# A GCN and attention kernel whose engines work by pairs of slots instead of single slots

**Trace summary.** How to read it: one execution, slowest core, us unless ns; L and a number is a source line. 1 busy time by engine, 2 the same in 40 slices (tenths; PEclk the granted TensorE clock), 3 DMA queues, 4 the chain that set the end, 5 groups by cost and what they waited for, 6 DMA issues and landing times.

```text
span 1259.2 us, 30352 instructions
## 1 busy us (share of the span) xinstructions
PE 1180.9 (94%) x10706; PEld 999.8 (79%) x10706; DVE 938.1 (75%) x2607; ACT 796.4 (63%) x1764; POOL 330.4 (26%) x906
## 2 busy tenths in 40 slices
PE   7789999999999999999999999999999999999987
PEld 5668887888788888887888788887887888888865
DVE  3547777777777777778777777787777777777786
ACT  3256666666666666666666666666676666666676
POOL 3103132231322323132231322323122231322131
PEclk9989999999999999999999999999999999999999
DMA  5290937729185490936729186490946729275480
GB/s 180 39 186 23 160 74 120 132 45 163 55 137 108 67 182 21 156 81 111 142 40 163 53 139 113 64 184 14 159 86 95 158 34 159 61 119 85 58 145 18
DMA packets 91589, 130.02 MB, mean 103 GB/s; under 512 B 7336, under 2 KB 42288, under 8 KB 91440
## 3 DMA queue, kind: packets, MB, share of 16 engines
q1 hardware_dynamic: 91440, 128.09, 57.8%
HBM read 44.18 MB, written 8.39 MB: 42 GB/s over the span
## 4 chain that ended last, share of the span: by engine, by line
PE 80%; DVE 10%; issue 3%; ACT 3%; DMA 3%; SPq 0%; POOL 0%; DVEq 0%; POOLq 0%; ACTq 0%
PE job L372 40%; PE turn L495 14%; PE ctx_ps L519 10%; PE score L479 8%; PE ctx_ps L537 4%; PE ctx_ps L523 2%; DVE masked L685 2%; PE job L451 1%; DVE xn L861 1%; DMA q_stack<-q_l 1%; DVE hids_l L808 1%; PE job L418 1%; ACT hid L600 1%; DMA mask<-in_adj 1%; DVE stats L843 1%
## 5 line engine op out<-in xcount | busy, mean ns | idle before, releaser
L585 ACT ACTIVATE probs<-masked,shift 128x512 f32<-128x512 f32 x512 | 367.2, 717 | 75.9 <-POOL shift L919 75.8
L685 DVE CUSTOM_DVE_ANT_0 masked<-score,mask 128x512 f32<-128x512 f32 x512 | 349.8, 684 | 11.2 <-PE score L479 7.8
L919 POOL TENSOR_SCALAR shift<-rowmax 128x1 f32<-128x1 f32 x512 | 109.6, 215 | 773.8 <-DVE rowmax L685 765.6
L495 PE MATMUL turn<-ident,probs 128*128 128x128 f32 x2048 | 307.6, 273 | 0.9 <-DVE probsT L698 0.6
L571 ACT ACTIVATE probsT<-turn 128x512 f32<-128x512 f32 x384 | 228.9, 596 | 122.2 <-PE turn L495 118.5
L495 PEld LDWEIGHTS turn<-ident,probs 128*128 128x128 f32 x2048 | 254.4, 140 | 51.4 <-issue 2.2
L479 PE MATMUL score<-k_stack,q_stack 128*128 128x512 f32 x512 | 216.9, 424 | 9.2 <-DMA q_stack<-q_l 5.9
L827 DVE TENSOR_TENSOR prod_l<-job,prod_h 128x512 fp32r<-128x512 f32 x96 | 66.4, 691 | 116.8 <-ACT prod_h L610 116.8
L519 PE MATMUL ctx_ps<-probsT,v_use 128*32 128x128 f32 x4096 | 138.4, 276 | 0.7 <-ACT probsT L571 0.7
L610 ACT ACTIVATE prod_h<-job 128x512 fp32r<-128x512 f32 x96 | 57.4, 598 | 120.9 <-PE job L372 120.9
L519 PEld LDWEIGHTS ctx_ps<-probsT,v_use 128*32 128x32 f32 x4096 | 104.0, 109 | 22.2 <-issue 18.6
(11 more groups left out here) (102 smaller groups left out, 2419.0 us busy)
## 6 DMA issues: line engine op xcount, KB each, us to landing
adj_in<-in_adj SPq DMA_DIRECT2D x16, 1024.0 KB, 6.0
mask<-in_adj SPq DMA_DIRECT2D x64, 256.0 KB, 7.5
k_stack<-k_h SPq DMA_DIRECT2D x64, 256.0 KB, 5.6
k_stack<-k_l SPq DMA_DIRECT2D x64, 256.0 KB, 8.3
q_stack<-q_h SPq DMA_DIRECT2D x64, 256.0 KB, 9.8
q_stack<-q_l SPq DMA_DIRECT2D x64, 256.0 KB, 11.3
x_in<-in_x SPq DMA_DIRECT2D x16, 512.0 KB, 8.0
v_use<-v_new SPq DMA_DIRECT2D x32, 256.0 KB, 5.7
```

What stands on the lines that cost most here:

```text
L495: last = pe.transpose(turn_ps[k % 2][:, c * P:(c + 1) * P], probs[:, k % 4, c * P:(c + 1) * P], ident[:])
L585: act.activation(probs[:, k % 4, :], masked[:, k % MASKED, :], ACT.Exp, bias=shift[:, h:h + 1], scale=SCORE_SCALE, accum_out=rowsum[:, ste ...
L685: dve.tensor_tensor_reduce(masked[:, i % MASKED, :], score_ps[i % 2][:], mask[:, t, :], 1.0, float(np.finfo(np.float32).min), ALU.mult, AL ...
L919: pool.tensor_scalar(shift[:, h:h + 1], rowmax[:, h:h + 1], -SCORE_SCALE, None, ALU.mult).then_inc(shift_ready, 1)
```

**Old kernel.**

| | before |
|---|---|
| median of 3 runs | 1261.74 us |
| profiled execution, its own time | 1261.02 us |
| span of the profiled execution | 1259.2 us |
| granted TensorE clock, mean | 0.994 |
| PE busy | 1180.9 us, 94% |
| DVE busy | 938.1 us, 75% |
| ACT busy | 796.4 us, 63% |
| POOL busy | 330.4 us, 26% |
| exponential L585, with its accumulator read | 717 + 192 ns, 512 times |
| copy of transposed probabilities on ACT, L571 | 596 ns, 384 times |
| mask product on DVE, L685 | 684 ns, 512 times |

**Reference program.**

```python
def _gcn_layer(x, adj, W, b):
    support = jnp.einsum('bnf,fh->bnh', x, W)
    return jnp.einsum('bnm,bmh->bnh', adj, support) + b
...
x = jax.nn.relu(_gcn_layer(batch_graph, adj, W1, b1))
x = jax.nn.relu(_gcn_layer(x, adj, W2, b2))
out = _gcn_layer(x, adj, W3, b3)
...
q, k, v = (proj(Wq, bq), proj(Wk, bk), proj(Wv, bv))
scores = jnp.einsum('bhqd,bhkd->bhqk', q, k) * SCALE
mask = (adj_matrix + bond_matrix)[:, None, :, :]     # both are adj
scores = scores * mask
attn = jax.nn.softmax(scores, axis=-1)
ctx = jnp.einsum('bhqk,bhkd->bhqd', attn, v)
...
x = _layernorm(x + _L0_gnn_ref(x, adj, ...), axis=-1)
x = _layernorm(x + _L1_gnn_ref(x, adj, adj, ...), axis=-1)
```

**Modification.** The loop of each engine goes over 16 pairs of slots for each graph instead of 32 slots. On TensorE a pair is: two scores, an output product (in some odd pairs) or a context (in even pairs), the eight transposes, the transpose of the reciprocals (even pairs), then the jobs of the pair. PLAN is written by pairs; pair 11 has no job. H1 and H1 + 1 are made in two parts. The jobs run 3 pairs ahead instead of 5 slots. ScalarE takes the exponential ahead of the copy, and converts jobs after both slots' work. VectorE masks two scores first and converts jobs last. GpSimd computes rstd1 ahead of its work on x and on the residual. NORM2_LAG goes from 13 to 15. On the DMA queue one store and one stacking change places.

```diff
-PARTS = [2 if j in (AX, AX + 1, H2, H2 + 1) else 1 for j in range(JOBS)]
+PARTS = [2 if j in (AX, AX + 1, H1, H1 + 1, H2, H2 + 1) else 1 for j in range(JOBS)]
+
 PLAN = {
-    0: [(0, 0), (1, 0)], 1: [(2, 0), (3, 0)],
-    2: [(AX, 0)], 3: [(AX, 1)], 5: [(AX + 1, 0)], 6: [(AX + 1, 1)],
-    7: [(H1, 0)], 8: [(H1 + 1, 0)],
-    10: [(S2, 0)], 11: [(S2 + 1, 0)],
-    12: [(H2, 0)], 14: [(H2, 1)], 15: [(H2 + 1, 0)], 16: [(H2 + 1, 1)],
-    17: [(S3, 0)], 18: [(S3 + 1, 0)],
-    20: [(OUT3, 0)], 21: [(OUT3 + 1, 0)], 22: [(OUT3 + 2, 0)], 23: [(OUT3 + 3, 0)],
-    25: [(X_T, 0), (X_T + 1, 0)],
-    26: [(K0, 0)], 27: [(Q0, 0)], 28: [(V, 0)], 29: [(V + 1, 0)], 30: [(K1, 0)], 31: [(Q1, 0)],
+    0: [(0, 0), (1, 0), (2, 0)],
+    1: [(3, 0), (AX, 0)],
+    2: [(AX, 1), (AX + 1, 0)],
+    3: [(AX + 1, 1), (H1, 0), (H1 + 1, 0)],
+    4: [(H1, 1), (H1 + 1, 1)],
+    5: [(S2, 0), (S2 + 1, 0)],
+    6: [(H2, 0), (H2 + 1, 0)],
+    7: [(H2, 1), (H2 + 1, 1)],
+    8: [(S3, 0), (S3 + 1, 0)],
+    9: [(OUT3, 0), (OUT3 + 1, 0)],
+    10: [(OUT3 + 2, 0), (OUT3 + 3, 0)],
+    12: [(X_T, 0), (X_T + 1, 0)],
+    13: [(K0, 0), (Q0, 0)],
+    14: [(V, 0), (V + 1, 0)],
+    15: [(K1, 0), (Q1, 0)],
 }
...
-AHEAD = 5
...
+AHEAD = 3
...
@@ TensorE
-                    scores(b, i)
-                    turn(b, i)
-                    context(b, i)
-                    out_product(b, i)
+                    scores(b, first)
+                    scores(b, second)
+                    out_product(b, first)
+                    context(b, second)
+                    turn(b, first)
+                    turn(b, second)
+                    turn_reciprocals(b, second)
                     for j, part in PLAN.get(r, []):
                         job(graph, j, part)
...
@@ ScalarE
-                    copy_turned(b, i)
-                    exponentials(b, i)
-                    if i in SPLIT_X_SLOTS:
-                        split_x(b, SPLIT_X_SLOTS.index(i))
+                    for i in (2 * p, 2 * p + 1):
+                        exponentials(b, i)
+                        copy_turned(b, i)
+                    for i in (2 * p, 2 * p + 1):
+                        if i in SPLIT_X_SLOTS:
+                            split_x(b, SPLIT_X_SLOTS.index(i))
                     for j in jobs_in(r):
                         job(graph, j)
...
@@ VectorE
+                    normalising = OUT3 + 3 in jobs_in(r - 1)
+                    if normalising:
                         normalise1(graph, 0)
-                    mask_scores(b, i)
-                    if OUT3 + 3 in jobs_in(r - NORM1_LAG):
+                    mask_scores(b, first)
+                    mask_scores(b, second)
+                    if normalising:
                         normalise1(graph, 1)
-                    reciprocals(b, i)
-                    copy_reciprocals(b, i)
-                    copy_turned(b, i)
+                    reciprocals(b, second)
+                    widen_reciprocals(b, second)
+                    copy_turned(b, first)
+                    moments2(b, first)
+                    variance2(b, first)
+                    copy_reciprocals(b, second)
+                    normalise_context(b, second)
+                    residual2(b, second)
+                    normalise2(b, second)
                     for t in outs:
                         residual1(graph, t)
-                    widen_reciprocals(b, i)
-                    normalise_context(b, i)
                     for t in outs:
                         moments1(graph, t)
-                    residual2(b, i)
+                    for t in outs:
+                        variance1(graph, t)
                     for j in jobs_in(r):
                         if not OUT3 <= j < X_T:
                             job(graph, j)
```

More of the change, by code:

```diff
@@ L36 @@
 BANK = [(j + (j >= X_T)) % JOB_BANKS for j in range(JOBS)]
-PARTS = [2 if j in (AX, AX + 1, H2, H2 + 1) else 1 for j in range(JOBS)]
+PARTS = [2 if j in (AX, AX + 1, H1, H1 + 1, H2, H2 + 1) else 1 for j in range(JOBS)]
 PLAN = {
-    0: [(0, 0), (1, 0)], 1: [(2, 0), (3, 0)],
-    2: [(AX, 0)], 3: [(AX, 1)], 5: [(AX + 1, 0)], 6: [(AX + 1, 1)],
-    7: [(H1, 0)], 8: [(H1 + 1, 0)],
-    10: [(S2, 0)], 11: [(S2 + 1, 0)],
-    12: [(H2, 0)], 14: [(H2, 1)], 15: [(H2 + 1, 0)], 16: [(H2 + 1, 1)],
-    17: [(S3, 0)], 18: [(S3 + 1, 0)],
-    20: [(OUT3, 0)], 21: [(OUT3 + 1, 0)], 22: [(OUT3 + 2, 0)], 23: [(OUT3 + 3, 0)],
-    25: [(X_T, 0), (X_T + 1, 0)],
-    26: [(K0, 0)], 27: [(Q0, 0)], 28: [(V, 0)], 29: [(V + 1, 0)], 30: [(K1, 0)], 31: [(Q1, 0)],
-}
-assert [x for i in sorted(PLAN) for x in PLAN[i]] == [(j, k) for j in range(JOBS) for k in range(PARTS[j])]
+    0: [(0, 0), (1, 0), (2, 0)],
[13 more added lines that the diff above has]
+    15: [(K1, 0), (Q1, 0)],
+}
+for last in (False, True):
+    made = [j for pair in sorted(PLAN) for j, part in PLAN[pair] if part == (PARTS[j] - 1 if last else 0)]
+    assert made == list(range(JOBS))
 RELU_JOBS = (H1, H1 + 1, H2, H2 + 1)
@@ L59 @@
 EXP_LAG, TRANSPOSE_LAG = 1, 4
-RINV_LAG, PV_LAG, CTX_LAG, WO_LAG, Y2_LAG, STATS2_LAG, NORM2_LAG = 7, 9, 9, 10, 11, 12, 13
-NORM1_LAG = 1
+RINV_LAG, PV_LAG, CTX_LAG, WO_LAG, Y2_LAG, STATS2_LAG, NORM2_LAG = 7, 9, 9, 10, 11, 12, 15
 SPLIT_X_SLOTS, LO_OF_X_SLOTS = (9, 13), (11, 14, 17, 18)
-RESIDUAL_SLOTS, X_WITH_BIAS_SLOTS = (6, 10, 12, 15), (20, 21, 22, 24)
-AHEAD = 5
-QKVO = ((1, 7, 12), (0, 10, 15), (2, 25, 26), (3, 25, 27))
-GCN_SLOT, BIAS_SLOT = 1, 3
+RESIDUAL_SLOTS, X_WITH_BIAS_SLOTS = (8, 10, 12, 14), (20, 21, 22, 24)
+AHEAD = 3
+QKVO = ((1, 2, 4), (0, 4, 6), (2, 10, 11), (3, 10, 12))
+GCN_PAIR, BIAS_PAIR = 0, 1
 DRAIN_SLOTS = NORM2_LAG - 3
@@ L84, in gcn_attention_kernel @@
     SLOTS = HEADS * NT
+    PAIRS = SLOTS // 2
     STEPS = SLOTS // GROUP
@@ L213, in iterations, with ahead @@
                 iteration(b)
-        def ahead(b, slot):
-            return (b, 1 + (slot + AHEAD) // SLOTS), (slot + AHEAD) % SLOTS
+        def ahead(b, pair):
+            return (b, 1 + (pair + AHEAD) // PAIRS), (pair + AHEAD) % PAIRS
         def starting(graph):
@@ L221, in starting, with pairs, jobs_in @@
             return b + off == 0
-        def slots(b):
+        def pairs(b):
             if b == -2:
[L225 to L230, removed]
+                return range(PAIRS - AHEAD, PAIRS)
+            return range(DRAIN_SLOTS // 2 if b == B else PAIRS)
+        def jobs_in(pair):
+            return [j for j, part in PLAN.get(pair, []) if part == PARTS[j] - 1]
         def last_in_bank(j):
@@ L334, in iteration @@
                     stack_group(b - 1, 1, "k")
+                    stack_group(b - 1, 1, "q")
                     store((b, -1), 1)
-                    stack_group(b - 1, 1, "q")
                     load_mask(b - 1, NT - 1)
@@ L429, in job @@
                     last = three(bank[:], lambda i, c: w_gcn[i][:, 0, c, f * P:(f + 1) * P],
-                                 lambda i, c: axT_part[i][:, c, :], FC, sources=sources)
+                                 lambda i, c: axT_part[i][:, c, :], FC, part, PARTS[j], sources)
                 elif j < H2 or S3 <= j < OUT3:
@@ L521, in context, with turn_reciprocals @@
                                   start=(c == 0), stop=(c == NT - 1), tile_position=(0, DH * h))
-                pe.wait_ge(rinv_ready, due(graph, STEPS, step + 1))
+            def turn_reciprocals(b, i):
+                if (i - PV_LAG) % GROUP:
+                    return
+                graph, k = ago(b, i, PV_LAG)
+                if not exists(graph):
+                    return
+                pe.wait_ge(rinv_ready, due(graph, STEPS, k // GROUP + 1))
                 pe.transpose(rinv_ps, rinv_wide[:], ident[:]).then_inc(pv_made, 1)
@@ L540, in iteration @@
             def iteration(b):
-                for i in slots(b):
-                    graph, r = ahead(b, i)
+                for p in pairs(b):
+                    graph, r = ahead(b, p)
+                    first, second = 2 * p, 2 * p + 1
                     if starting(graph):
-                        for n, (w, turn_slot, _) in enumerate(QKVO):
-                            if r == turn_slot:
+                        for n, (w, turn_pair, _) in enumerate(QKVO):
+                            if r == turn_pair:
                                 turn_weights(n, w)
-                    scores(b, i)
-                    turn(b, i)
-                    context(b, i)
-                    out_product(b, i)
+                    scores(b, first)
[5 more added lines that the diff above has]
+                    turn_reciprocals(b, second)
                     for j, part in PLAN.get(r, []):
                         job(graph, j, part)
-                    if starting(graph) and r == BIAS_SLOT:
+                    if starting(graph) and r == BIAS_PAIR:
                         turn_biases()
@@ L623, in iteration @@
             def iteration(b):
-                for i in slots(b):
-                    graph, r = ahead(b, i)
```

(29 more changed lines are left out.)

**Effect.** Slower: a run takes 2.3% more time than it did.

The changed kernel takes 1290.48 us (median of four runs, 1287.63 to 1292.14) against 1261.26 us before: a ratio of 1.0231, with a 95% interval of 1.0207 to 1.0255. It is slower by 29 us.

A forecast was written before the change was run, and what follows sets the result against it. It took TensorE, busy for 94% of the span, to bound the steady state, and summed 1261.7 - 11 (hids_l) - 11 (adjT_l) - 20 (xn) + 26 (short pairs) = about 1245 us, range 1220 to 1274 us.

The forecast's parts named there:

- the 20 us on xn: X_T transposes' wait on xn: should go, with 3.9 us of TensorE work ahead of X_T against 1.34.
- the two short pairs: Ahead of X_T, 2.6 and 2.2 us on TensorE: second scores, then K0, wait about 1.6 us a graph, 26 us.
- the change can only alter waits: TensorE's steady state: no matmul added or removed, so only waits can change, three of them together 49 us.
- the wait on hids_l: S3 on TensorE: 1.34 us of work ahead instead of 0.67 takes about 11 us off the 17.9.
- the wait on adjT_l: ADJ_T on TensorE: ADJ_T + 3 comes a pair after the job whose bank it takes; its 11 us should go.
- prologue and drain stay within 2 us: Start and end of the kernel: claimed to stay as before, within 2 us.
- The strongest way to the other side: ScalarE's conversions, VectorE's masks and jobs in a circle: 0.25 us per pair adds 64 us, near 1310 us; slower overall 0.29.
- At half that cost: The same circle through ScalarE's conversion and VectorE's mask at half its cost per pair: kernel near 1275 us.

**Why the prediction was wrong.**

It forecast 1245 us, in a range of 1220 to 1274; measured were 1290.48 us. The main cause of the loss is the order of GpSimd's queue: in the pair that ends with the last OUT3 job (the output of the third GCN layer), rstd1, the factor of the layer norm, was put ahead of the last residual of the running graph. rstd1 has to wait for the OUT3 jobs; the residual has to wait for nothing new, but is queued behind it; VectorE's normalisation needs the residual done, since it overwrites what the residual reads; the masks are queued behind the normalisation, and the scores need the masks. With rstd1 put back behind the residual, and nothing else altered, the kernel took 1239.33 us instead of 1290.48. With rstd1 still first but the residuals moved to earlier slots, it took 1243.58 us.

- That the 20 us on xn (the normalised GCN output, which the X_T jobs transpose) go, because 3.9 us of TensorE's work stand ahead of X_T instead of 1.34, and that only ScalarE's and VectorE's load in the two short pairs comes in their place: this is the step that failed. The row of xn did shrink, from 20.0 to 3.3 us. But the sum had no term for what VectorE's normalisation itself waits for, the residual in GpSimd's queue. VectorE stood 38.5 us before it, and the scores that follow the pair without a job waited 38.3 us, 2.47 us in nearly every graph. The new order of GpSimd was told with the change, and GpSimd, busy for 26% of the span, was in no term of the sum. With rstd1 put back behind the residual the row of xn is as small, 3.1 us, without this wait; so the gain on xn was forecast rightly, and the missing term turned it into a loss.
- That the change can only alter waits, as it adds and removes no matmul: it held for the number of matmuls (10,706 in both), but waits alter more than themselves. TensorE's granted clock was at half in 15 stretches instead of 4, and ten of the 15 begin within 2 us of the end of one of the new waits. With ten useless matmuls a graph in the idle time the kernel spent 19.9 us at the half clock instead of 61.6 and took 1279.67 us, so 10.8 of the 51.2 us that the queue's order cost came through the clock. The Trainium skill, "TensorE: Matmul & The Clock Gate", section Terms, puts the penalty at about the throttled time times (1 - K/N), where K of every N clock pulses are let through; an estimate from that page for the 41.7 us less at half the clock (61.6 - 19.9) is 20.9 us. The run gave back 10.8 us, and the measurement decides.
- That more independent work before S3 (the first jobs of the third layer) takes 11 us off the wait on hids_l, the low part of the hidden layer: it fell from 17.9 to 8.7 us, by 9.2. In a graph of the steady state it fell from 1.0 to 0.3 us, so the 0.67 us of the forecast was right there. That the wait on adjT_l goes, 11 us: it went.
- That the two short pairs cost 26 us, 1.6 us a graph, since ScalarE and VectorE have more to do there than TensorE: near in size. With rstd1 behind the residual they take 2.80 and 3.00 us from first score to first score, where the forecast counted 2.6 and 2.2 us of TensorE's work, and the context behind them starts 1.03 us after its pair's first score, against 0.56 us in a pair where it need not wait: by these numbers an estimate of 1.5 us a graph, 24 us in 16. Of the forecast waits the second score's came in the second of the two pairs only (its two scores took 1.11 us, those of the first 0.63); the rest is the transposes and that context, which wait for ScalarE's copies, and not K0. The 3.0 us for two exponentials and two copies hold for ScalarE in one of the two pairs: it makes 384 of the 512 copies, and in every second pair one of the two is VectorE's.
- That prologue and drain stay within 2 us: too low. By the first transposes of each graph's adj in the timelines, with rstd1 behind the residual the second graph's begin 3.0 us later than before (63.6 against 60.6 us), and from the last graph's to the end it is 143.1 against 139.4 us; between them 28.8 us are gained.
- The strongest way to the other side, a circle through ScalarE's late conversion that costs 0.25 us in each pair: the direction came about, the mechanism didn't. With ScalarE's and VectorE's order by pairs left as it is and rstd1 behind the residual, the kernel runs at 1239.33 us, and a graph takes 73.6 us from one first transpose of adj to the next, against 75.8 before. (At half that cost, 32 us, the forecast's own sum gives 1277 us, not 1275.)

Put together: all of the change but GpSimd's place for rstd1 gains 22 us (1261.3 to 1239.3), that place costs 40.3 us in waiting (to 1279.7), and the clock another 10.8 us (to 1290.5). That 1239.3 us lie so near the forecast of 1245 is in part luck: prologue and drain cost 6.7 us more, which the sum had at nothing, and TensorE's busy time fell by 4.2 us with the same matmuls (1180.9 to 1176.7), which no term foresaw and no run explains.

**What to carry to other kernels.**

When work is regrouped, walk through every queue, the idle one too: an instruction that waits for something late must stand behind all that is ready and wanted by others. An engine that is busy for a quarter of the span can carry the chain for 2.5 us in each turn of the loop. And a change in TensorE's waits should be judged with the granted clock beside it, because the idle time can cost a second time afterwards: here 10.8 us on top of 40.3.

**What the runs showed of the hardware.**

Time at the lower clock cost less than half of its length. From about 450 us on, the changed kernel had one stretch of 3.4 us at half the clock in every second graph only; those graphs took 77.3 to 77.4 us, the others 76.3 us: 1.0 us for 3.4 us at 0.50. The wait ahead of it was the same in both kinds, 2.47 or 2.48 us, so the same idle time let the clock fall in one graph and not in the next of the same execution. TensorE's timeline of the changed kernel behind that wait, first in a graph with the half clock, then in the next, without it:

```profile
433.05 1.91 PE L460 MATMUL job<-ident,xn 128*128 128x128 f32 x8
434.62 1.04 PE L488 MATMUL score<-k_stack,q_stack 128*128 128x512 f32 x2
```

```profile
510.07 1.04 PE L460 MATMUL job<-ident,xn 128*128 128x128 f32 x8
510.86 0.71 PE L488 MATMUL score<-k_stack,q_stack 128*128 128x512 f32 x2
511.89 1.08 PE L528 MATMUL ctx_ps<-probsT,v_use 128*32 128x128 f32 x32 [0.31 <-ACT probsT L591]
```

The eight transposes took 1.91 us instead of 1.04. But at the full clock TensorE then waits 0.31 us for ScalarE's copy, and at the half clock it comes to the context without waiting: a part of what the slow clock costs is idle time that would have been there anyway.

On GpSimd a tensor_tensor with pow of only 128x2 elements took 0.73 us on average (32 times), as long as an add of 128x256 (0.74 us, 64 times), so the tiny rstd1 delays what is queued behind it as much as a whole residual does.
